# k and v in PSUM banks of four image rows, with exp(k) evicted twice

## The diff under test

k and v get banks of their own, of four rows each. ScalarE evicts the k bank twice, once contiguous into `krow` (which shares memory with `etile`) and once turned into `z`; the context product reads `krow`. `vrow` has three slots of four rows, and the context runs two groups behind. The unused result of the squares is written over `a_lo` (first image) or `bk` (the others). The weights are loaded behind the fourth chunk of x rather than the second.

```diff
-VROWS, BEHIND = 4, 3
+VROWS, BEHIND = 3, 2
...
-        vrow = sb("vrow", [W, VROWS, 2, C])
+        vrow = sb("vrow", [W, VROWS, TR, C])
         etile = sb("etile", [C, ETILES, TR * W])
+        krow = etile[0:W].rearrange("p s (r c) -> p s r c", c=C)
...
-                    if first_image(b) and n == 1:
+                    if first_image(b) and n == DIRS - 1:
...
-                act.activation(sqjunk[:], feat[:, d], ACT.Square, accum_out=sq[:, d, ch:ch + 1]).then_inc(squared, 1)
+                act.activation(squares[0 if first_image(b) else 1][:], feat[:, d], ACT.Square, accum_out=sq[:, d, ch:ch + 1]).then_inc(squared, 1)
...
-                for g in range(U_KV):
-                    ps = stage(i, AT_KV + g)[0:W, 0:4 * C].rearrange("p (r c) -> p r c", c=2 * C)
-                    act.activation(z[:, :, 2 * g:2 * g + 2], ps[:, :, 0:C].rearrange("p r c -> p c r"), ACT.Exp)
-                    act.activation(vrow[:, g % VROWS], ps[:, :, C:2 * C], ACT.Identity).then_inc(stage_evac, 1)
+                for g in range(U_KV // 2):
+                    ps = stage(i, AT_KV + 2 * g)[0:W, 0:TR * C].rearrange("p (r c) -> p r c", c=C)
+                    act.activation(krow[:, g % VROWS], ps, ACT.Exp)
+                    act.activation(z[:, :, g * TR:(g + 1) * TR], ps.rearrange("p r c -> p c r"), ACT.Exp).then_inc(stage_evac, 1)
+                    ps = stage(i, AT_KV + 2 * g + 1)[0:W, 0:TR * C].rearrange("p (r c) -> p r c", c=C)
+                    act.activation(vrow[:, g % VROWS], ps, ACT.Identity).then_inc(stage_evac, 1)
...
-                evacuated(i, AT_KV + g)
-                for r in range(2):
-                    last = pe.matmul(ctx_ps[0:C, 0:C], vrow[:, g % VROWS, r, :], z[:, :, 2 * g + r],
-                                     start=(g == 0 and r == 0), stop=(g == U_KV - 1 and r == 1))
+                evacuated(i, AT_KV + 2 * g + 1)
+                for r in range(TR):
+                    last = pe.matmul(ctx_ps[0:C, 0:C], vrow[:, g % VROWS, r, :], krow[:, g % VROWS, r, :],
+                                     start=(g == 0 and r == 0), stop=(g == U_KV // 2 - 1 and r == TR - 1))
...
-                for g in range(U_KV + BEHIND):
-                    if g < U_KV:
-                        ps = stage(i, AT_KV + g)
-                        for r in range(2):
-                            h = 2 * g + r
-                            last = pe.matmul(ps[0:W, r * 2 * C:(r + 1) * 2 * C], x1[:, h * W:(h + 1) * W], wkv[:],
-                                             start=(r == 0), stop=(r == 1), skip_group_check=True)
-                        last.then_inc(stage_full, 1)
+                for g in range(U_KV // 2 + BEHIND):
+                    if g < U_KV // 2:
+                        for part in range(2):
+                            ps = stage(i, AT_KV + 2 * g + part)
+                            for r in range(TR):
+                                h = TR * g + r
+                                last = pe.matmul(ps[0:W, r * C:(r + 1) * C], x1[:, h * W:(h + 1) * W],
+                                                 wkv[:, part * C:(part + 1) * C], start=(r == 0), stop=(r == TR - 1),
+                                                 skip_group_check=True)
+                            last.then_inc(stage_full, 1)
```

More of the change, by code:

```diff
@@ L157, in build @@
         res = sb("res", [C, RES, GR * W])
-        vrow = sb("vrow", [W, VROWS, 2, C])
+        vrow = sb("vrow", [W, VROWS, TR, C])
         etile = sb("etile", [C, ETILES, TR * W])
+        krow = etile[0:W].rearrange("p s (r c) -> p s r c", c=C)
+        assert ETILES == VROWS
         wp_hi, wp_lo = sb("wp_hi", [C, 9, C], F32R), sb("wp_lo", [C, 9, C], F32R)
-        a_hi, a_lo = sb("a_hi", [C, 9, C], F32R), sb("a_lo", [C, 9, C], F32R)
-        bk = sb("bk", [C, 9, C])
+        a_hi = sb("a_hi", [C, 9, C], F32R)
+        ABYTES = 9 * C * 4
+        arena3 = sb("arena3", [128, 2 * ABYTES // 4])
+        k0 = nc.sbuf_base - 2 * ABYTES
+        a_lo = nc.alloc_sbuf_tensor_at("a_lo", [C, 9, C], F32R, offset=k0)
+        bk = nc.alloc_sbuf_tensor_at("bk", [C, 9, C], F32, offset=k0 + ABYTES)
+        squares = [nc.alloc_sbuf_tensor_at(f"squares{n}", [C, CR * W], mybir.dt.bfloat16, offset=k0 + n * ABYTES)
+                   for n in range(2)]
+        assert CR * W * 2 <= ABYTES
         wkv = sb("wkv", [C + 1, 2 * C])
@@ L177, in build @@
         sq = sb("sq", [C, DIRS, NCH])
-        sqjunk = sb("sqjunk", [C, CR * W], mybir.dt.bfloat16)
         l0v = sb("l0v", [C, 20])
```

## The program it belongs to

```python
q, k, v = jnp.split(conv1x1(x, w_qkv), 3, axis=1)
q = jax.nn.softmax(q.reshape(b, nh, d, N), axis=-1)
k = jax.nn.softmax(k.reshape(b, nh, d, N), axis=-1)
context = jnp.einsum('bhdn,bhen->bhde', k, v)
out = jnp.einsum('bhde,bhdn->bhen', context, q).reshape(b, c, h, w)
...
x_fft = jnp.fft.fftn(x, axes=(-2, -1)).real
x_mid = jax.nn.gelu(conv1x1(x_fft, w_q1), approximate=False)
qf = jnp.fft.ifftn(conv1x1(x_mid, w_q2), axes=(-2, -1)).real
...
attnf = jax.nn.softmax(jnp.einsum('bhdn,bhen->bhde', qf, k) * temperature, axis=-1)
```

## Baseline

| | us |
|---|---|
| median of 3 runs | 3965.91 (3960.94 to 3970.87) |
| the profiled execution | 3964.9 |
| its span | 3963.1 |
| TensorE matmul busy | 3760.3 (95%) |
| TensorE weight loads busy | 3091.5 (78%) |
| VectorE busy | 3030.4 (76%) |
| ScalarE busy | 1624.7 (41%) |
| chain that ended last: TensorE, VectorE | 77%, 12% |

### Its profile

One profiled execution on the slowest core, in us unless ns is written; L12 is line 12 of the kernel. 1 busy time (PEld: TensorE's weight loads), 2 busy tenths in 40 slices (PEclk: granted clock), 3 DMA queues, 4 the chain that ended last, 5 costly groups with the idle time before them and its releaser, 6 DMA issues.

```text
span 3963.1 us, 56863 instructions
## 1 busy us (share of the span) xinstructions
PE 3760.3 (95%) x21394; PEld 3091.5 (78%) x21394; DVE 3030.4 (76%) x2829; ACT 1624.7 (41%) x2912; POOL 210.3 (5%) x376
## 2 busy tenths in 40 slices
PE   4659999999999999999999999999999999999998
PEld 2348788978799687977889787996879777897977
DVE  7988988789778898679887897789986797753020
ACT  3413662237521564126622375215641266202430
POOL 1001000100001000000001000010001000010000
PEclk8879999999999999999999999999999999999999
DMA  4354222923156221732228231562217322260002
GB/s 112 97 147 112 65 64 44 218 63 77 37 124 168 59 65 39 178 98 65 64 47 214 63 77 40 122 166 60 68 36 194 82 74 55 53 163 25 1 7 30
DMA packets 164717, 344.13 MB, mean 87 GB/s; under 512 B 110336, under 2 KB 110576, under 8 KB 164432
## 3 DMA queue, kind: packets, MB, share of 16 engines
q1 hardware_dynamic: 141392, 255.36, 26.1%
q0 software_dynamic: 23040, 84.95, 9.8%
HBM read 189.27 MB, written 150.99 MB: 86 GB/s over the span
## 4 chain that ended last, share of the span: by engine, by line
PE 77%; DVE 12%; issue 7%; ACT 2%; DMA 1%; POOL 0%; SPq 0%; DVEq 0%; ACTq 0%; POOLq 0%
PE banks L941 15%; PE banks L942 15%; PE banks L947 15%; DVE feat L702 7%; PE banks L979 6%; PE banks L956 6%; PE banks L1009 6%; PE banks L966 4%; PE banks L1021 3%; PE banks L972 2%; PE banks L973 2%; DVE e_lo L725 2%; DMA feat<-feats_d 1%; DVE e_hi L718 1%; PE banks L995 0%
## 5 line engine op out<-in xcount | busy, mean ns | idle before, releaser
L702 DVE SCALAR_TENSOR_TENSOR feat<-xin,w,feat 96x1536 f32<-96x1536 f32 x540 | 943.2, 1808 | 1.1
L941 PE MATMUL banks<-e_hi,wp_hi 96*96 96x384 f32 x1728 | 587.6, 341 | 23.4 <-DVE e_lo L828 12.0
L941 PE MATMUL banks<-e_hi,a_hi 96*96 96x384 f32 x1728 | 591.9, 343 | 15.2 <-ACT a_hi L572 15.2
L942 PE MATMUL banks<-e_lo,a_hi 96*96 96x384 f32 x1728 | 590.1, 342 | 0.0
L942 PE MATMUL banks<-e_lo,wp_hi 96*96 96x384 f32 x1728 | 586.6, 340 | 0.0
L702 DVE SCALAR_TENSOR_TENSOR feat<-xin,wh,feat 96x1536 f32<-96x1536 f32 x288 | 520.5, 1807 | 43.8 <-ACT feat L488 42.9
L702 DVE SCALAR_TENSOR_TENSOR feat<-xin,wv,feat 96x1536 f32<-96x1536 f32 x288 | 520.5, 1807 | 8.9 <-ACT feat L488 8.9
L500 ACT ACTIVATE sqjunk<-feat 96x1536 bf16<-96x1536 f32 x192 | 284.4, 1481 | 258.7 <-DVE feat L702 255.8
L563 ACT ACTIVATE res<-banks 96x768 f32<-96x768 f32 x96 | 77.5, 808 | 689.2 <-PE banks L947 689.2
L947 PE MATMUL banks<-e_hi,a_lo 96*96 96x384 f32 (+1 forms) x1728 | 337.1, 339 | 0.0
L947 PE MATMUL banks<-e_hi,wp_lo 96*96 96x384 f32 (+1 forms) x1728 | 336.1, 338 | 0.0
(11 more groups left out here) (147 smaller groups left out, 4921.7 us busy)
## 6 DMA issues: line engine op xcount, KB each, us to landing
feats_d<-feat SPq DMA_DIRECT2D x160, 576.0 KB, 4.1
feat<-feats_d SPq DMA_DIRECT2D x160, 576.0 KB, 6.5
feat<-in_x SPq DMA_DIRECT2D x48, 576.0 KB, 7.1
res<-in_x POOLq DMA_DIRECT2D x96, 288.0 KB, 4.1
out<-x POOLq DMA_DIRECT2D x96, 288.0 KB, 2.8
out<-res POOLq DMA_DIRECT2D x96, 288.0 KB, 4.4
xin<-in_x SPq DMA_DIRECT2D x32, 792.0 KB, 8.9
xin<-in_x SPq DMA_DIRECT2D x16, 684.0 KB, 9.9
```

Of the source, the lines that this page charges most:

```text
L702: dve.scalar_tensor_tensor(out=dst, in0=src, scalar=taps_w[d](k), in1=dst, op0=ALU.mult, op1=ALU.add).then_inc(tap_done, 1)
L941: pe.matmul(dst, whi[:, t, :], rows(e_hi, a0, n, dx), start=(t == CENTRE_FIRST[0]), stop=False)
L942: pe.matmul(dst, whi[:, t, :], rows(e_lo, a0, n, dx), start=False, stop=False)
```

## Expected

TensorE was taken to bound the kernel; 11.5 us gained in each of seven overlapped images and 14 us in the last make 94 us, plus about 1 us at the start: 3871 us, range 3848 to 3905.

## Measured

The kernel now needs 2.7% less time.

The kernel takes 3861.53 us (median of 4 runs, 3859.57 to 3863.07), the kernel before 3968.39 us beside it (3960.94 to 3971.88). The ratio is 0.9733, with a 95% interval of 0.9716 to 0.9750: 2.7% faster, 106.9 us by the medians. The profiled executions differ by 101.6 us in span (3963.1 and 3861.5 us).

What follows compares the result with a forecast made beforehand.

Steps and rivals of the forecast that it cites:

- The main cause: Context product in the k/v stage: reading contiguous exp(k) takes 192 passes from about 0.163 to 0.086 us, 15 us less.
- TensorE, 14 us an image: k/v stage: context 15 us less, projection about 1 us more; the stage falls from 65 to about 51 us.
- The loss where the next image is served, 2.5 us: Seven overlapped images: VectorE's 14.4 us slack takes up almost all the advance; 2.5 us off for ScalarE's squares, leaving 11.5 us.
- ScalarE busy for 50.5 us of the k/v stage, level with TensorE's 51 us: Overlapped k/v stage: 72 evictions of 0.487 us, 35 instead of 27.8 us, raise busy time from 43.2 to 50.5 us.
- The start, 1 us for the later load of the weights: Start of the kernel: loading the weights later is worth about 1 us.
- The sum: Whole kernel: 11.5 us in each of seven overlapped images and 14 us in the last, 94 us in all.
- The way to a slower kernel: k/v stage: 97-row passes bound by weight load stay at 0.164 us, 94 us a stage, about 4205 us; slower 0.03.

## Review

### Why the prediction was right, and where its terms were off

The prediction was 3871 us, with 3848 to 3905 us as its range; measured were 3861.53 us.

- **The main cause.** The prediction said that the context product pays for reading exp(k) turned, one float every 384 bytes, and that a contiguous copy would halve its passes. That holds. A pass fell from 0.163 to 0.086 us; with only that read turned back, and all else of the change kept, the passes took 0.164 us and the kernel 3976.32 us, 114.8 us more than the 3861.53 us. With a contiguous copy, and the read of it, as the only thing added to the kernel before, the kernel took 3859.43 us. The faster read is the whole gain.
- **TensorE, 14 us an image.** Predicted from the passes of another matmul group that had the same 96x96 shape and a contiguous read. The last image, which has nothing beside it, gained 14.1 us.
- **The loss where the next image is served, 2.5 us.** Measured 2.1 us: the seven cycles gained 12.0 us each instead of 11.5 us. The cause named was that VectorE's taps (the steps of the next image's convolutions) don't get faster, and that ScalarE squares them ahead of the softmax tiles. That cause is at work, but only about a third of the loss lies where it was put, so the size of this term is in part luck. In the first image, the stretch from the gram matrices to the 3x3 convolution lost 0.7 us. ScalarE waits there 3.89 us for a tap, and the tiles begin at 566.11 us, 2.1 us behind the last matmul of the gram matrices (564.0 us); in the kernel before, the tiles began 1.4 us behind it (582.08 and 580.7 us). The k/v stage and the second DFT together gained 12.9 us, against 14.1 us in the last image. Most of these 1.2 us went at the start of the second DFT, where ScalarE waited 2.57 us for a tap with evictions behind it, and TensorE then 0.80 us for one of them (its row of 517.91 us): from its first matmul of that DFT to this one it took 3.67 us, in the kernel before 2.73 us without a wait. No run took these waits away, so their price is read from the trace and not shown by an experiment. Timeline after the change, rows of ScalarE and TensorE, the second DFT first:

```profile
515.53 1.48 ACT L509 ACTIVATE squares<-feat 96x1536 bf16<-96x1536 f32 x1 [2.57 <-DVE feat L713]
...
517.02 1.60 ACT L545 ACTIVATE s<-banks 96x384 f32<-96x384 f32 x4
...
517.91 0.90 PE L983 MATMUL banks<-s,mats 96*96 96x392 f32 x2 [0.80 <-ACT s L545]
...
557.68 1.48 ACT L509 ACTIVATE squares<-feat 96x1536 bf16<-96x1536 f32 x1 [3.89 <-DVE feat L713]
...
566.11 0.56 ACT L566 ACTIVATE etile<-banks,nmax 96x384 f32<-96x384 f32 x1
```

- **ScalarE busy for 50.5 us of the k/v stage, level with TensorE's 51 us.** This step was too high. It took the length of a record, 0.487 us for 384 elements, as the time that an eviction occupies the engine. ScalarE's evictions overlap: their starts are 0.37 us apart (below). In the last image its busy time in the stage rose by 3.7 us, from 27.84 to 31.53 us, and not by 7 us; in the overlapped stage it is busy 44.7 of 50 us. It did not change the forecast time, because a level ScalarE added nothing to the forecast; TensorE stayed full, 49.87 of the 50 us. The same error made me expect 6 to 9 us more an image for the kernel before with only the contiguous copy added, in banks of two rows; it was as fast as the change.
- **The start, 1 us for the later load of the weights.** Between the two traces it was 3.8 us. Three traces with early and four with late weights put the part of the loads at about 1.8 us; the rest is scatter.
- **The sum.** 94 us for the images and 1 us at the start were forecast; the traces have 97.8 us and 3.8 us. The other 5 us of the 106.9 us between the medians are scatter: the profiled execution of the kernel before lies 3.5 us under its median (3964.9 and 3968.39 us), and that of the kernel after 1.5 us above it (3863.07 and 3861.53 us).
- **The way to a slower kernel**, a pass with 97 rows that stays at 0.164 us however few its columns, did not come: with 96 columns it takes 0.085 us.

Timeline of ScalarE in the overlapped stage after the change; the starts of the evictions are 0.37 us apart, their records 0.47 to 0.50 us long:

```profile
496.26 0.47 ACT L554 ACTIVATE etile<-banks 96x384 f32<-96x384 f32 x1
496.63 0.47 ACT L555 ACTIVATE z<-banks 96x384 f32<-96x384 f32 x1
497.01 0.48 ACT L557 ACTIVATE vrow<-banks 96x384 f32<-96x384 f32 x1
497.38 0.49 ACT L554 ACTIVATE etile<-banks 96x384 f32<-96x384 f32 x1
```

The Trainium skill, Perfetto Trace Analysis, in Optimizing Scalar/DVE Operations, gives ScalarE about 51 ns of access time on PSUM beside its work, and says that the profiled latency holds about twice that, as the write's acknowledgement overlaps the next instruction. With the 0.833 ns an element of the Trainium skill's page ScalarE: Activation LUTs, What ACT_TABLE_LOAD costs, 51 ns make an estimate of 371 ns for 384 elements and 211 ns for 192. The starts here, 0.37 us apart, and those of the run with 192 elements, 0.21 us apart, agree. The fixed part that this second page names itself, 186 ns less 93 ns of overlap, would make 413 and 253 ns, and the starts are closer together than that. The records, 0.47 to 0.50 us, are longer than twice 51 ns would make them (an estimate of 422 ns).

The other parts of the change brought little or nothing to the time. The banks of four rows cost about 1 us an image on TensorE: the kernel with all of the change but the contiguous read was 8 us slower than the kernel before. The new place of the squares' result was changed alone in no run, so its price is not shown.

### What to carry to other kernels

Look in the profile for two groups of matmuls of the same shape with different record lengths, and then at how each reads its moving operand: 339 against 248 ns was the whole of this 2.7%. A second eviction of the same PSUM bank, in the order in which TensorE will read it, is cheap on an engine that is not the bound. Two interleaved rows are enough for the fast read; whether one such layout can then serve both readers, without a second eviction, no run here tried. Take what an instruction costs from the distance between starts in a run of them without gaps, not from the length of its record.

### What the runs showed of the hardware

- TensorE's float32 moving operand, 96 columns a pass: 0.086 us with contiguous floats, the same with one float every 8 bytes (0.69 us for eight passes), 0.170 us with one every 16 bytes, 0.164 us with one every 384 bytes. From 8 to 16 bytes, that is from two floats to one in each 16 bytes, the pass costs the double, and from 16 to 384 bytes nothing more; other steps were not run. The 16-byte step was even a little slower than the 384-byte one (records of 350 and 342 ns in the median, 3983.86 and 3976.32 us for the kernel, the former from one run). Why is open.
- A pass of 96 columns read slowly costs as much as one of 192 columns read fast (0.163 and 0.165 us), so half of the columns was no saving at all.
- ScalarE kept its pace of one 192-element eviction in 0.21 us while its records grew from about 0.32 us, where it was not pressed, to nearly 0.9 us. Whose delay the long records hold can't be read from these traces.
